# One scan over both halves of a state, with a new order list

### Which function is being tuned?

```python
def step(h, inp):
    d_t, B_t, C_t, u_t = inp
    dA = jnp.exp(d_t[..., None] * A)
    dBu = d_t[..., None] * B_t[:, None, :] * u_t[..., None]
    h = dA * h + dBu
    y = jnp.einsum('bds,bs->bd', h, C_t)
    return (h, y)
...
# layers: mixture of 8 experts with a shared one (mix) -> selective scan (pre, scan)
#         -> attention with 16 heads (att) -> mixture of 15 experts with a shared one (ffn)
```

### What does the change do?

The two decay tiles of one bank each become one tile of two banks. VectorE runs one scan operation over 1024 values in place of two over 512, after both exponentials, and signals once for a state; both exponentials of the next state wait for that one signal, where each waited for the scan of its own half. The whole list `ORDER` is replaced by another with the same items; the head of it is shown. In it the transposes of the routing weights of the first group (`mix.cwA/0`) stand behind two pairs of gate products.

```diff
-    set.mix mix.xT/0 mix.lgA/0 mix.router/0 mix.cwA/0 mix.m0/0 mix.w0/0 mix.m1/0 mix.m2/0 mix.m3/0 mix.w1/0 mix.w2/0
-    mix.w3/0 mix.m4/0 mix.moe/0 mix.xy/0 set.scan mix.norm/0 mix.xT/1 mix.xnT/0 mix.lgA/1 mix.router/1 pre.u0/0
+    set.mix mix.xT/0 mix.lgA/0 mix.router/0 mix.m0/0 mix.m1/0 mix.cwA/0 mix.m2/0 mix.w0/0 mix.m3/0 mix.w1/0 mix.w2/0
+    mix.w3/0 mix.m4/0 mix.moe/0 set.scan mix.xy/0 mix.norm/0 mix.xT/1 mix.xnT/0 mix.lgA/1 pre.u0/0 mix.router/1
...
-    "scan": {**{f"h{s}": [f"state{s}_0", f"state{s}_1"] for s in range(NS)}, **{f"r{s}": [f"read{s}"] for s in range(NS)}},
+    "scan": {**{f"h{s}": [f"state{s}"] for s in range(NS)}, **{f"r{s}": [f"read{s}"] for s in range(NS)}},
...
-        decay = [ctx.enter_context(nc.psum_tensor(f"decay{h}", [P, 512], F32)) for h in range(2)]
+        decay_of = ctx.enter_context(nc.psum_tensor("decay", [P, 1024], F32))
+        decay = [decay_of[:, h * 512:(h + 1) * 512] for h in range(2)]
...
                     for h in range(2):
                         if s:
-                            act.wait_ge(*dve_scan.at(f"state{s - 1}_{h}", g))
+                            act.wait_ge(*dve_scan.at(f"state{s - 1}", g))
                         elif g:
-                            act.wait_ge(*dve_scan.at(f"state{NS - 1}_{h}", g - 1))
+                            act.wait_ge(*dve_scan.at(f"state{NS - 1}", g - 1))
...
                     dve.wait_ge(*pool_scan.at(f"drive{s}", g))
-                    for h in range(2):
-                        half = slot[:, h * T:(h + 1) * T]
-                        dve.wait_ge(*act_scan.at(f"decay{s}_{h}", g))
-                        dve.tensor_tensor_scan(half, decay[h][:], half, 0.0, ALU.mult,
-                                               ALU.add).then_inc(*dve_scan.done(f"state{s}_{h}", g))
+                    dve.wait_ge(*act_scan.at(f"decay{s}_1", g))
+                    dve.tensor_tensor_scan(slot, decay_of[:], slot, 0.0, ALU.mult,
+                                           ALU.add).then_inc(*dve_scan.done(f"state{s}", g))
                 else:
-                    dve.wait_ge(*dve_scan.at(f"state{s}_1", g))
+                    dve.wait_ge(*dve_scan.at(f"state{s}", g))
```

More of the change, by code:

```diff
@@ L76 @@
[L76 to L129, removed]
-    scan.h1/4 att.V3/2 mix.m3/5 att.W3/2 att.xn2T/3 ffn.norm/2 scan.c1/4 scan.r1/4 scan.a2/4 mix.m4/5 mix.xT/6
@@ L141 @@
-    pre.sp/5 scan.r12/4 scan.a13/4 scan.b15/4 scan.h13/4 ffn.e13/2 mix.m0/6 scan.a14/4 scan.c13/4 scan.r13/4 att.W1/3
-    scan.h14/4 att.V2/3 scan.rows/5 mix.m1/6 scan.c14/4 scan.a15/4 scan.r14/4 mix.m2/6 att.T3/3 scan.h15/4 mix.cwA/6
-    scan.c15/4 scan.r15/4 ffn.e14/2 mix.w0/6 mix.w1/6 pre.r0/5 ffn.acc14/2 pre.du/5 att.end/4 ffn.fin/2 mix.m3/6
-    mix.w2/6 scan.b0/5 att.mask/4 scan.a0/5 scan.b1/5 scan.h0/5 att.W2/3 att.op/4 att.V3/3 scan.c0/5 att.norm/4
-    mix.w3/6 scan.skip/5 scan.b2/5 att.W3/3 att.xn2T/4 ffn.norm/3 scan.r0/5 mix.m4/6 scan.a1/5 att.q0/4 scan.h1/5
@@ L146 @@
-    att.q1/4 att.q2/4 ffn.xfT/3 scan.a2/5 att.q3/4 mix.xT/7 scan.h2/5 ffn.lgD/3 att.q4/4 ffn.router/3 scan.b3/5
-    scan.a3/5 att.q5/4 att.q6/4 scan.c1/5 pre.r1/5 scan.r1/5 att.q7/4 att.k/4 scan.h3/5 scan.c2/5 att.v/4 scan.a4/5
-    scan.r2/5 scan.b4/5 att.S0/4 ffn.cwD/3 mix.lgA/7 scan.h4/5 mix.router/7 ffn.z15/3 mix.moe/6 ffn.e0/3 scan.b5/5
-    scan.c3/5 scan.r3/5 att.S1/4 att.P0/4 ffn.acc-1/3 scan.c4/5 scan.a5/5 mix.cwA/7 scan.b6/5 att.N0/4 ffn.e1/3
-    scan.h5/5 ffn.e2/3 scan.r4/5 ffn.e3/3 scan.a6/5 scan.h6/5 mix.xy/6 ffn.e4/3 scan.a7/5 scan.b7/5 scan.c5/5
@@ L156 @@
-    scan.h12/5 scan.r12/5 scan.b14/5 pre.su0/6 ffn.e13/3 pre.su1/6 scan.a13/5 pre.bc/6 scan.h13/5 att.V1/4 scan.c13/5
-    pre.d/6 att.N3/4 ffn.e14/3 pre.sp/6 scan.b15/5 att.W1/4 scan.a14/5 scan.r13/5 att.T2/4 scan.rows/6 scan.h14/5
-    scan.c14/5 scan.a15/5 scan.r14/5 ffn.acc14/3 scan.h15/5 att.V2/4 scan.c15/5 scan.r15/5 mix.m2/7 mix.w1/7 att.T3/4
-    ffn.fin/3 scan.skip/6 att.W2/4 att.end/5 pre.du/6 att.op/5 scan.b0/6 mix.w2/7 att.mask/5 att.V3/4 scan.c0/6
-    att.norm/5 scan.a0/6 att.W3/4 att.xn2T/5 ffn.norm/4 pre.r0/6 scan.h0/6 scan.b1/6 scan.r0/6 scan.b2/6 pre.r1/6
@@ L166 @@
-    scan.b7/6 mix.xnT/7 scan.r5/6 scan.h6/6 att.T0/5 att.S2/5 scan.c6/6 scan.a7/6 att.V0/5 scan.b8/6 scan.r6/6
-    scan.h7/6 ffn.e5/4 scan.c7/6 scan.a8/6 att.T1/5 scan.b9/6 scan.r7/6 scan.h8/6 att.P2/5 ffn.e6/4 scan.c8/6 att.S3/5
-    scan.b10/6 att.W0/5 att.N2/5 scan.a9/6 att.P3/5 ffn.e7/4 scan.r8/6 ffn.e8/4 ffn.e9/4 scan.h9/6 scan.a10/6
-    scan.c9/6 scan.b11/6 ffn.e10/4 scan.r9/6 scan.b12/6 scan.h10/6 att.V1/5 scan.a11/6 scan.c10/6 pre.u0/7 scan.r10/6
-    scan.c11/6 scan.h11/6 scan.b13/6 scan.a12/6 pre.u1/7 scan.r11/6 scan.h12/6 pre.su0/7 att.N3/5 scan.c12/6
@@ L171 @@
-    scan.b14/6 pre.su1/7 ffn.e11/4 scan.a13/6 scan.r12/6 ffn.e12/4 scan.h13/6 pre.bc/7 scan.b15/6 scan.a14/6
-    scan.c13/6 att.W1/5 att.T2/5 scan.r13/6 scan.h14/6 scan.a15/6 scan.c14/6 att.V2/5 scan.r14/6 pre.d/7 scan.c15/6
-    scan.h15/6 ffn.e13/4 scan.r15/6 ffn.e14/4 pre.sp/7 att.T3/5 pre.du/7 scan.a0/7 scan.rows/7 scan.skip/7 att.end/6
-    ffn.acc14/4 scan.b0/7 ffn.fin/4 scan.h0/7 att.W2/5 att.op/6 scan.a1/7 att.V3/5 att.norm/6 scan.c0/7 scan.b1/7
-    scan.b2/7 scan.r0/7 att.W3/5 scan.b3/7 att.xn2T/6 scan.c1/7 scan.h1/7 att.q0/6 att.q1/6 ffn.norm/5 scan.r1/7
@@ L181 @@
-    scan.c7/7 scan.r7/7 scan.a8/7 scan.h8/7 att.V0/6 scan.c8/7 ffn.e6/5 scan.r8/7 scan.a9/7 att.T1/6 scan.h9/7
-    att.S2/6 att.W0/6 ffn.e7/5 scan.b10/7 scan.b11/7 scan.c9/7 att.P2/6 scan.r9/7 att.S3/6 scan.c10/7 ffn.e8/5
-    scan.a10/7 scan.b12/7 att.N2/6 scan.h10/7 att.V1/6 scan.r10/7 scan.a11/7 att.P3/6 ffn.e9/5 scan.h11/7 att.W1/6
-    scan.c11/7 scan.b13/7 ffn.e10/5 scan.r11/7 ffn.e11/5 scan.a12/7 ffn.e12/5 att.N3/6 scan.b14/7 scan.h12/7 ffn.e13/5
-    scan.c12/7 scan.a13/7 scan.r12/7 scan.h13/7 att.T2/6 scan.a14/7 scan.c13/7 ffn.e14/5 scan.b15/7 scan.r13/7
@@ new lines @@
+    mix.w3/0 mix.m4/0 mix.moe/0 set.scan mix.xy/0 mix.norm/0 mix.xT/1 mix.xnT/0 mix.lgA/1 pre.u0/0 mix.router/1
+    pre.u1/0 pre.su0/0 pre.su1/0 pre.bc/0 pre.d/0 scan.c0/0 scan.rows/0 pre.sp/0 pre.du/0 scan.b0/0 mix.cwA/1 mix.m0/1
+    mix.m1/1 scan.a0/0 mix.w0/1 scan.skip/0 scan.h0/0 mix.m2/1 scan.b1/0 scan.b2/0 scan.a1/0 scan.r0/0 scan.b3/0
+    scan.h1/0 scan.c1/0 scan.a2/0 scan.r1/0 scan.h2/0 mix.m3/1 mix.w1/1 scan.c2/0 scan.b4/0 scan.r2/0 scan.b5/0
+    mix.w2/1 scan.a3/0 mix.w3/1 mix.m4/1 scan.c3/0 scan.h3/0 pre.r0/0 scan.a4/0 mix.moe/1 scan.r3/0 mix.xT/2 mix.xy/1
@@ new lines @@
+    scan.c4/0 scan.h4/0 scan.b6/0 scan.a5/0 mix.norm/1 scan.h5/0 set.last scan.r4/0 mix.lgA/2 scan.a6/0 mix.router/2
+    mix.xnT/1 pre.r1/0 scan.b7/0 scan.c5/0 scan.r5/0 scan.b8/0 pre.u0/1 scan.h6/0 pre.su0/1 scan.c6/0 scan.a7/0
+    scan.r6/0 pre.u1/1 scan.h7/0 scan.b9/0 scan.c7/0 scan.a8/0 scan.r7/0 scan.c8/0 scan.b10/0 scan.h8/0 scan.a9/0
+    scan.r8/0 mix.cwA/2 scan.h9/0 scan.b11/0 scan.c9/0 mix.m0/2 scan.r9/0 scan.c10/0 scan.a10/0 pre.su1/1 scan.h10/0
+    mix.m1/2 scan.a11/0 scan.b12/0 scan.r10/0 pre.r0/1 scan.b13/0 scan.c11/0 scan.h11/0 scan.a12/0 mix.w0/2 scan.r11/0
@@ new lines @@
+    scan.h12/0 pre.bc/1 scan.b14/0 scan.a13/0 scan.c12/0 scan.r12/0 scan.c13/0 scan.h13/0 scan.b15/0 scan.r13/0
+    scan.a14/0 scan.h14/0 scan.c14/0 scan.a15/0 pre.d/1 scan.r14/0 scan.h15/0 scan.c15/0 scan.r15/0 pre.sp/1 mix.m2/2
+    mix.w1/2 pre.du/1 att.end/0 pre.r1/1 scan.rows/1 mix.m3/2 mix.w2/2 scan.b0/1 att.op/0 att.mask/0 scan.c0/1
+    scan.b1/1 scan.a0/1 att.norm/0 scan.h0/1 scan.skip/1 scan.r0/1 mix.m4/2 att.xn2T/0 scan.a1/1 att.q0/0 scan.h1/1
+    att.q1/0 scan.b2/1 mix.w3/2 att.q2/0 mix.xT/3 scan.c1/1 scan.b3/1 scan.a2/1 att.q3/0 scan.r1/1 att.q4/0 att.q5/0
@@ new lines @@
+    scan.h2/1 scan.a3/1 scan.c2/1 att.q6/0 att.q7/0 scan.r2/1 scan.b4/1 scan.b5/1 att.k/0 scan.h3/1 scan.c3/1
+    scan.r3/1 att.v/0 att.S0/0 scan.c4/1 scan.a4/1 scan.h4/1 att.P0/0 att.S1/0 scan.b6/1 scan.a5/1 mix.moe/2 att.N0/0
+    scan.r4/1 scan.h5/1 mix.xy/2 mix.lgA/3 scan.a6/1 scan.c5/1 scan.b7/1 att.T0/0 scan.h6/1 mix.norm/2 att.P1/0
+    scan.r5/1 att.S2/0 scan.a7/1 scan.b8/1 att.N1/0 att.V0/0 scan.c6/1 scan.h7/1 scan.r6/1 mix.m0/3 scan.a8/1
+    mix.xnT/2 scan.b9/1 att.T1/0 scan.h8/1 scan.c7/1 scan.r7/1 att.P2/0 att.S3/0 scan.c8/1 mix.router/3 pre.u0/2
@@ new lines @@
+    scan.b10/1 att.N2/0 scan.r8/1 scan.a9/1 scan.b11/1 scan.h9/1 att.P3/0 scan.a10/1 pre.u1/2 pre.su0/2 pre.su1/2
+    scan.c9/1 scan.r9/1 scan.b12/1 scan.c10/1 scan.h10/1 scan.a11/1 att.N3/0 scan.r10/1 scan.h11/1 mix.cwA/3
+    scan.b13/1 att.W0/0 pre.bc/2 scan.c11/1 scan.r11/1 mix.m1/3 scan.a12/1 scan.h12/1 att.V1/0 scan.c12/1 mix.m2/3
+    scan.b14/1 scan.r12/1 scan.a13/1 att.W1/0 pre.d/2 scan.h13/1 scan.c13/1 scan.b15/1 scan.r13/1 pre.sp/2 mix.m3/3
+    scan.a14/1 mix.w0/3 scan.h14/1 scan.c14/1 att.T2/0 scan.a15/1 mix.w1/3 scan.r14/1 att.V2/0 mix.w2/3 pre.r0/2
@@ new lines @@
+    scan.c15/1 att.T3/0 scan.h15/1 scan.r15/1 mix.m4/3 pre.r1/2 att.end/1 att.W2/0 scan.rows/2 pre.du/2 scan.a0/2
```

(39 more changed lines are left out.)

99 lines of the change are left out of this document (60 added, 39 removed).

### What did one profiled run look like?

How to read it: one execution, slowest core, us unless ns; L and a number is a source line. 1 busy time by engine, 2 the same in 40 slices (tenths; PEclk the granted TensorE clock), 3 DMA queues, 4 the chain that set the end, 5 groups by cost and what they waited for, 6 DMA issues and landing times. The chain is left out here.

```text
span 1080.3 us, 17818 instructions
## 1 busy us (share of the span) xinstructions
PE 943.2 (87%) x5420; PEld 598.6 (55%) x5420; DVE 884.0 (82%) x2442; ACT 729.2 (68%) x1977; POOL 732.6 (68%) x318
## 2 busy tenths in 40 slices
...
GB/s 154 96 79 30 50 42 63 36 29 44 51 107 99 61 52 106 73 90 62 70 89 81 62 53 105 99 50 42 90 99 80 61 80 92 56 13 90 50 69 108
DMA packets 63863, 77.34 MB, mean 72 GB/s; under 512 B 13303, under 2 KB 31648, under 8 KB 63768
## 3 DMA queue, kind: packets, MB, share of 16 engines
...
## 5 line engine op out<-in xcount | busy, mean ns | idle before, releaser
L681 POOL TENSOR_TENSOR y_sum<-y_sum,chain 128x1024 f32<-128x1024 f32 x128 | 302.7, 2364 | 116.2 <-DVE chain L1158 102.8
L671 POOL TENSOR_TENSOR chain<-du,b_wide 128x1024 f32<-128x1024 f32 x128 | 304.7, 2389 | 45.6 <-DVE du L1140 37.7
L1152 DVE TENSOR_TENSOR_SCAN chain<-decay,chain 128x512 f32<-128x512 f32 x256 | 297.5, 1204 | 14.7 <-POOL chain L671 9.0
L905 ACT ACTIVATE sc<-sc,neg_max 128x129 f32<-128x129 f32 x512 | 197.8, 392 | 15.7 <-DVE neg_max L1189 15.7
L851 ACT ACTIVATE decay<-delta,a_neg 128x508 f32<-128x508 f32 x256 | 168.9, 682 | 54.4 <-DVE chain L1152 52.6
L687 POOL TENSOR_TENSOR sc<-sc,den 128x2048 f32<-128x2048 f32 x32 | 115.5, 3610 | 85.5 <-DVE den L1196 85.5
L1466 PEld LDWEIGHTS ffn_sum<-f_w,fh 128*128 128x128 f32 x960 | 125.8, 194 | 76.2 <-issue 38.3
L1158 DVE TENSOR_TENSOR chain<-chain,c_wide 128x1024 f32<-128x1024 f32 x128 | 154.9, 1211 | 3.9 <-PE c_wide L1387 1.9
L1189 DVE CUSTOM_DVE_ANT_0 sc<-work,bias,s_null 128x128 f32<-128x128 f32 x512 | 141.2, 346 | 15.3 <-PE work L1432 15.1
L1466 PE MATMUL ffn_sum<-f_w,fh 128*128 128x128 f32 x960 | 131.6, 281 | 10.5 <-DVE fh L1218 10.4
L1301 PE MATMUL work<-xf_t,f_w 128*128 128x512 f32 x240 | 128.1, 618 | 3.1 <-DVE neg_max L1189 2.9
...
## 6 DMA issues: line engine op xcount, KB each, us to landing
b_wide<-b_dram SPq DMA_DIRECT2D x128, 256.0 KB, 3.2
cw_wide<-cw_dram SPq DMA_DIRECT2D x120, 256.0 KB, 3.4
...
```

The costliest lines, as they stand in the source:

```text
L671: pool.tensor_tensor(slot.rearrange("p (h t) -> p h t", h=2), du[:], b_wide[:, k % 4, :].unsqueeze(1).to_broadcast([P, 2, T]), ALU.mult).t ...
L681: pool.tensor_tensor(y_sum[:], y_sum[:], chain_slot(s, g), ALU.add).then_inc(*pool_scan.done(f"y{s}", g))
L905: ins = act.activation(sc[:, s, h, :], sc[:, s, h, :], ACT.Exp, bias=neg_max[:, s, h:h + 1], scale=-1.0, accum_out=den[:, s, h:h + 1])
L1152: dve.tensor_tensor_scan(half, decay[h][:], half, 0.0, ALU.mult, ALU.add).then_inc(*dve_scan.done(f"state{s}_{h}", g))
```

### How fast was the old version?

| what | value |
|---|---|
| median of 3 runs | 1080.2 us (1079.79 to 1080.53) |
| profiled execution | 1082.18 us, span 1080.3 us |
| TensorE (PE) busy | 943.2 us, 87% |
| VectorE (DVE) busy | 884.0 us, 82% |
| ScalarE (ACT) busy | 729.2 us, 68% |
| GpSimd (POOL) busy | 732.6 us, 68% |
| scan operations, L1152 | 256, 297.5 us busy, 1204 ns each |
| decay exponentials, L851 | 256, 168.9 us busy, 682 ns each, 54.4 us idle before them |
| mean granted TensorE clock | 0.946 |

### What happened to the run time?

Change in run time: -0.57%.

The kernel with the change takes 1072.1 us (median of 20 runs, 1069.4 to 1081.0), against 1080.1 us (median of 20 runs, 1078.3 to 1081.6). The ratio is 0.9943, with a 95% interval of 0.9925 to 0.9962. The profiled execution took 1071.43 us, its span is 1069.6 us. The profiled execution of the kernel before took 1082.18 us, more than any of its 20 runs, so the two traces are 10.7 us apart where the medians are 8.0 us apart. One of twelve runs of the kernel with the routing transposes put back, further down, took 1839.4 us and is left out of that kernel's figures.

A forecast was written before the change was run, and what follows sets the result against it. TensorE and VectorE were taken to pace the middle together, VectorE to lead earlier. The terms summed as 1080.2 - 6.5 - 2.5 + 1 = 1072.2 us; predicted 1072 us, between 1060 and 1082.

The forecast's parts named there:

- The price of the scan: VectorE, 128 states: joining two scans saves 0.09 us each (2.34 to 2.25 us), 11.5 us of VectorE time in all.
- row of plain products: VectorE: two products of 512 values take 1.27 us, one of 1024 takes 1.21 us, so joining saves at least 0.06 us.
- What VectorE's time is worth: Shorter VectorE queue helps fully early, in the middle only where TensorE waits for it: 6.5 of 11.5 us gained.
- The hand-over of the decays: Next state's exponentials cannot begin under the scan's second half; most hides between states about 7 us apart, 1 us lost.
- way to the slower side: Scans wait for exponentials, about 0.1 us more a state net, plus a few TensorE waits: 1087 us; slower had chance 0.19.
- The start: Kernel start: gate products ahead of the transposes fill TensorE's 4.44 us wait for routing weights; 2.5 us counted as gain.
- the clock of the first products: Kernel start, TensorE: the first pair of gate products takes 2.08 us at the low clock.
- The tail: Behind the last scan: stays as it was, no gain or loss counted.

### Why the total was right and the way to it was not

The kernel gained 0.57%, 1080.1 to 1072.1 us. The new list together with the later waits (both exponentials of a state wait until both halves of the scan before are done, and the scan waits for both) brings the whole of it: two separate scans with the same new list and the joined scan's waits took 1073.7 us, ratio 0.9938, against 0.9943 with the scans joined, so no gain from joining itself can be told, and the intervals leave room for some 3 us either way. The list alone, with the waits of before, has 0.998. Within the kernel the gain has two places. At the start gate products now fill the wait of 4.44 us that TensorE had; putting the transposes back ahead of them made the first scan start 3.0 us later and took the ratio to 0.9968 (the intervals overlap). The rest lies behind the last scan, where the two profiled executions differ by 5.5 us. There TensorE's granted clock was 0.72 and 0.81 in two stretches of before and 1.00 in the stretches at the same times after. That the clock makes this difference is argued from the traces; no run sets the clock by itself.

- **The price of the scan.** The prediction put 0.09 us a state and 11.5 us of VectorE's time on joining two scans into one. It was 0.04 us and 5.5 us: 2.324 us for the pair, 2.282 us for the one (VectorE's busy time as a whole fell by 6.0 us). Its own row of plain products gave 0.06 us as the least that joining would save, and even that was too much. The Trainium skill, "VectorE: DVE Perf Modes", section "The TRN2 errata", says that the latency of SBUF is exposed between instructions, so that a single large tile pays it once. By that the saving is a matter of instructions, and the trace agrees in kind. The 0.04 us is small because the second scan of a pair starts before the first has ended: a single one measured 1.204 us, so two would be 2.408 us, and the pair took 2.324 us.
- **What VectorE's time is worth.** The prediction counted a little over half of the saving, 6.5 us, as time of the kernel. This is the step that failed most. The scan phase, from the start of the first scan to the end of the last, shrank by 0.7 us in the profiled executions. With the old list and equal waits the joined scan did save 5.8 us, 1107.6 against 1101.8 us, where VectorE waited 27.5 us for exponentials and ScalarE 85.2 us for scans, so the two often took turns. With the new list it saved nothing that can be told: the scan phase took 875.9, 877.5 and 878.1 us in three executions with joined scans and 878.2 and 878.9 us in two with separate ones. What a saving on VectorE is worth hung on the list, and was no fixed share.
- **The hand-over of the decays.** The prediction named the later exponentials and counted 1 us, since a state comes round every 7 us. For the new list that holds: making both halves wait for each other cost it nothing, though ScalarE's idle time ahead of the exponentials rose from 41.0 to 66.4 us and VectorE's ahead of its scans from 4.2 to 15.0 us. For the old list it was off by a factor of more than 20. There the two late waits alone took the kernel from 1080.1 to 1107.6 us, and the joined scan with its waits to 1101.8 us. ScalarE's idle time ahead of the exponentials went from 52.6 to 89.2 us with the late waits, VectorE's ahead of its scans from 4.7 to 27.8 us. An engine goes through the list in order and holds, while it waits, all that is listed behind, so the mean distance of 7 us between states says little. That what counts is the other work that the list puts between a scan and the next exponential is a reading of this; which places of the list matter was not tried. The prediction's way to the slower side, 0.1 us more a state and a few waits of TensorE, had the right mechanism, but its 1087 us was 15 us short of what the joined scan takes with the old list, and the new list stopped it. Nor do its terms add up to 1087 us: 0.1 us in each of 128 states is 12.8 us, which gives 1093 us before any wait of TensorE.
- **The start.** The prediction counted 2.5 us for gate products ahead of the transposes. The trace gave 3.0 us for that item alone, and the two ratios 2.7 us. The first scan started 4.5 us earlier in all; the remaining 1.5 us cannot be told from scatter, as three executions with the old list had their first scan at 66.5, 67.5 and 68.1 us (four with the new start at 62.9 to 63.2 us). The prediction calls the clock of the first products low; they took 2.08 us a pair where later pairs took 1.02 us, but the profile's granted clock reads 1.00 there, so their slowness is shown and its cause is not.
- **The tail.** The prediction said that the tail, the part behind the last scan, stays as it was. No effect of its order can be told: with the old order put back the ratio was again 0.9943. But its length fell from 136.2 to 130.7 us in the two profiled executions. This missing term of about the size of the failed one is why the total, forecast as 1072 us, came out: that is luck.

The tail had nearly the same work in all eight kernels that were profiled, one execution of each. In this table its length goes broadly with the mean granted clock over it. Late waits are those of the changed kernel; with early waits, those of the kernel before, each half waits for its own half only. The last column is TensorE's wait for the residual sum behind the last scan, times are us:

| kernel | first scan | scan phase | tail | clock in the tail | wait |
|---|---|---|---|---|---|
| new list, two scans, early waits | 63.2 | 878.2 | 137.9 | 0.90 | 1.99 |
| before: old list, two scans, early waits | 67.5 | 876.6 | 136.2 | 0.94 | 2.43 |
| old list, two scans, late waits | 68.1 | 902.9 | 134.4 | 0.93 | 1.34 |
| whole change, old order in the tail | 62.9 | 878.1 | 131.9 | 0.97 | 1.45 |
| old list, joined scan | 66.5 | 902.0 | 131.7 | 0.95 | 1.29 |
| after: new list, joined scan | 63.0 | 875.9 | 130.7 | 0.98 | 1.48 |
| whole change, transposes put back | 66.0 | 877.5 | 130.6 | 0.99 | 1.48 |
| new list, two scans, late waits | 63.0 | 878.9 | 130.5 | 0.98 | 1.00 |

Three executions with the old list, and so with the same tail, took 131.7 to 136.2 us, so a short tail does not need the new list. The wait was 2.0 to 2.4 us in the two kernels with early waits and 1.0 to 1.5 us in the six with late ones. Its length alone does not decide what the clock does, though: behind 1.34 us the clock fell to 0.50, and behind 1.45 us it stayed at 1.00:

```profile
976.12 2.02 PE L1396 MATMUL work<-out_t,res_s 128*128 128x128 f32 x16 [1.34 <-DVE res_s L1166]
```

```profile
947.33 2.02 PE L1395 MATMUL work<-out_t,res_s 128*128 128x128 f32 x16 [1.45 <-DVE res_s L1165]
```

What the list buys must be read together with the dependencies: the list alone, with two scans and early waits, has a ratio of 0.998, the joined scan alone 1.0201, both together 0.9943. The list's worth is 0.2% under early waits and 2.6 to 3.1% under late ones.

How much of the tail's gain belongs to the change is not settled. The profiled execution of before, at 1082.2 us, is 2.1 us above its kernel's median, and part of its long tail may be its own. The single runs of the changed kernel spread over 1069.4 to 1081.0 us, with the granted clock beside them: the five fastest (1069.4 to 1069.9 us) had 0.955 to 0.957, the six slowest (1078.2 to 1081.0 us) 0.943 to 0.946; those between do not all follow (1071.9 us at 0.957, 1071.6 us at 0.947). The kernel before, whose clock lay at 0.945 to 0.952 in 17 runs, stayed within 1077.2 to 1083.2 us. So the changed kernel seems to keep the high clock in more of its runs and not in all. The waits alone moved the new list from 1077.6 to 1073.7 us, with the difference of the traces behind the last scan and a wait of 1.99 us there against 1.00 us; this points at the timing of the work around the last scan, and no run tried it by itself. The Trainium skill, "TensorE: Matmul & The Clock Gate", Part 1, says that the clock gate has two states, and that the number of matmuls that the same kernel runs at the lower clock at its start varies from run to run. The traces agree with the first: cut finely, the clock of before behind its last scan is 1.00, then 0.50, then 1.00 again, so a mean such as 0.72 is a mixture in time. Something like the second shows here in the tail, where waits of 1.34 and 1.45 us were followed by 0.50 in one execution and by 1.00 in another.
